# Attention and FFN layer: values matmuls in pairs of key tiles, the constant rows' matmuls ahead of them, TensorE's loop over six batches

**Profile.** One profiled execution on the slowest core, in us unless ns is written; L12 is line 12 of the kernel. 1 busy time (PEld: TensorE's weight loads), 2 busy tenths in 40 slices (PEclk: granted clock), 3 DMA queues, 4 the chain that ended last, 5 costly groups with the idle time before them and its releaser, 6 DMA issues.

```text
span 1805.3 us, 33056 instructions
## 1 busy us (share of the span) xinstructions
PE 1684.1 (93%) x9512; PEld 1102.3 (61%) x9512; DVE 1248.4 (69%) x2422; ACT 1119.1 (62%) x2122; POOL 1394.9 (77%) x903
## 2 busy tenths in 40 slices
PE   5777999999999999999999999999998999999986
PEld 4434666665665666666566656656666665666654
DVE  4665777776776777677777767767776776777644
ACT  1345667666666766566676666667665666666653
POOL 0255988887898788689878878987886898688883
PEclk9998999999999999999999999999999999999999
DMA  4554455444545544544554455455444445445300
GB/s 107 95 105 91 89 114 117 87 98 99 111 98 108 115 89 98 99 105 100 111 99 99 97 105 110 101 105 119 87 99 96 108 100 108 90 100 102 72 24 24
DMA packets 117135, 175.12 MB, mean 97 GB/s; under 512 B 18240, under 2 KB 54720, under 8 KB 116928
## 3 DMA queue, kind: packets, MB, share of 16 engines
q1 hardware_dynamic: 116928, 172.62, 45.8%
HBM read 53.02 MB, written 16.78 MB: 39 GB/s over the span
## 4 chain that ended last, share of the span: by engine, by line
PE 74%; issue 7%; DMA 7%; POOL 6%; DVE 4%; ACT 2%; SPq 0%; POOLq 0%; ACTq 0%; DVEq 0%
PE ps_f L696 14%; PE ps_st L621 12%; PE ps_s L600 12%; PE ps_pv L636 11%; PE ps_f L710 10%; DMA g_stack<-c_rows 7%; PE ps_m L667 3%; PE ps_m L647 3%; POOL hid_lo L447 2%; PE ps_m L678 2%; PE ps_m L567 2%; POOL tile_sum L417 2%; DVE row_neg L1003 1%; POOL tile_sum L413 1%; ACT c_rows L801 1%
## 5 line engine op out<-in xcount | busy, mean ns | idle before, releaser
L1003 DVE TENSOR_REDUCE row_neg<-ps_s 128x1 f32<-128x512 f32 x1024 | 692.1, 681 | 321.8 <-PE ps_s L600 314.6
L821 ACT ACTIVATE probs<-ps_st 128x512 f32<-128x512 f32 x1024 | 600.7, 599 | 302.0 <-PE ps_st L621 301.0
L417 POOL TENSOR_TENSOR tile_sum<-tile_sum,probs 128x1024 f32<-128x1024 f32 x256 | 607.2, 2389 | 9.8 <-ACT probs L821 9.7
L621 PE MATMUL ps_st<-g_stack,k_stack 100*128 100x512 f32 x1024 | 454.1, 444 | 25.8 <-issue 25.5
L600 PE MATMUL ps_s<-k_stack,g_stack 98*128 98x512 f32 x1024 | 421.6, 413 | 49.9 <-DMA g_stack<-c_rows 24.2
L696 PE MATMUL ps_f<-x_t,gu_hi 128*128 128x512 f32 x1536 | 424.0, 399 | 6.4 <-DVE tanh_g L1050 3.8
L413 POOL TENSOR_TENSOR tile_sum<-probs 128x1024 f32<-128x1024 f32 x128 | 303.3, 2391 | 97.2 <-ACT probs L821 71.7
L696 PEld LDWEIGHTS ps_f<-x_t,gu_hi 128*128 128x128 f32 x1536 | 287.2, 189 | 80.0 <-DVE tanh_g L1050 6.7
L621 PEld LDWEIGHTS ps_st<-g_stack,k_stack 100*128 100x128 f32 x1024 | 196.2, 192 | 222.7 <-issue 136.4
L636 PE MATMUL ps_pv<-probs,x_v 128*32 128x512 f32 x2048 | 276.7, 613 | 0.0
L600 PEld LDWEIGHTS ps_s<-k_stack,g_stack 98*128 98x128 f32 x1024 | 200.2, 196 | 98.7 <-issue 46.4
(11 more groups left out here) (113 smaller groups left out, 1650.8 us busy)
## 6 DMA issues: line engine op xcount, KB each, us to landing
k_stack<-xt SPq DMA_DIRECT2D x256, 128.0 KB, 2.5
g_stack<-gt_hi SPq DMA_DIRECT2D x128, 256.0 KB
x_a<-in_L_attn_x SPq DMA_DIRECT2D x32, 512.0 KB, 6.1
k_stack<-xt SPq DMA_DIRECT2D x256, 64.0 KB, 2.2
g_stack<-gt_lo SPq DMA_DIRECT2D x64, 256.0 KB
x_v<-in_L_attn_x SPq DMA_DIRECT2D x64, 256.0 KB, 4.6
x_r<-in_L_attn_x SPq DMA_DIRECT2D x32, 512.0 KB, 5.7
out_x<-x SPq DMA_DIRECT2D x32, 512.0 KB, 2.7
```

The lines of the kernel that those rows point to most:

```text
L417: nc.gpsimd.tensor_tensor(total, total, probs[:, here % RING, heads, :], ALU.add).then_inc(add_done, 1)
L621: mm(ps_st[:, j % 2, :], k_stack[0:ROWS, slot, k * P:(k + 1) * P], g_stack[0:ROWS, slot, :], start=True, stop=True).then_inc(st_ready, 1)
L821: nc.scalar.activation(probs[:, here % RING, j, :], ps_st[:, j % 2, :], ACT.Exp).then_inc(exp_done, 1)
L1003: v.tensor_reduce(row_neg[:, g, j, q:q + 1], ps_s[:, q % 2, :], AX.X, ALU.max, negate=True).then_inc(max_done, 1)
```

**Starting point.**

| what | value |
|---|---|
| time, median of 3 runs | 1810.45 us (1803.89 to 1812.93) |
| the profiled execution | 1807.13 us, span 1805.3 us |
| TensorE matmul busy | 1684.1 us (93%), 9512 matmuls |
| TensorE in 156 us of the steady loop (from 748 us) | 150.72 us busy, clock 1.00 |
| VectorE, ScalarE, GpSimd busy | 1248.4 us (69%), 1119.1 us (62%), 1394.9 us (77%) |
| values matmuls (L636) | 276.7 us busy, 2048 instructions |
| DMA queue of the kernel | 45.8% of 16 engines' span |

**Reference program.**

```python
xh = x.reshape(b, s, H, DH)
q = lowrank(xh, Uq, Vq, bq); k = lowrank(xh, Uk, Vk, bk); v = lowrank(xh, Uv, Vv, bv)
scores = einsum('bqhd,bkhd->bhqk', q, k) / DH ** 0.5
attn = softmax(scores, axis=-1)
x = layernorm(x + einsum('bhqk,bkhd->bqhd', attn, v).reshape(b, s, D))
h = silu(x @ (w_gate / 127).T) * (x @ (w_up / 127).T)
x = layernorm(x + h @ (w_down / 127).T)
```

**Modification.**

`values` runs in every second block over two key tiles, 16 matmul instructions instead of 8 (a float32 matmul is two): the first pair in blocks with i % 4 == 3, the second with i % 4 == 1, ahead of `prob_sums`. `probs` holds four key tiles, indexed by the key tile itself, and the waits of its writers follow. `make_c` moves from the end of block i % 4 == 1 to the place ahead of the second values call, and ScalarE copies the constant rows ahead of the sums; their DMA is issued in the same block. The attention copy moves from block i % 4 == 0 to the end of i % 4 == 1. TensorE's loop holds six batches and turns 4 times instead of 9, with 8 batches peeled instead of 5; the loops of the other engines stay.

```diff
-LAG_PV = 9
+LAG_PV = (11, 13)
+LAG_V = 6
+    PE_PEEL = 4 + (NB - 4) % (2 * RING)
+    PE_TRIPS = (NB - PE_PEEL) // (2 * RING)
-        probs = sb("probs", [P, RING, GH, SEQ])
+        probs = sb("probs", [P, T, GH, SEQ])
...
 load_v:
-                wait(sp, pv_done, (b.u(g) - 1) * T)
+                wait(sp, pv_done, (b.u(g) - 1) * 2)
 blocks of SyncE:
+                    if i % 4 == 1 and (b := at(s, i, LAG_G)):
+                        spread_c(b, i // 4)
                     if i % 4 == 2:
-                        if b := at(s, i, LAG_G + 1):
-                            spread_c(b, i // 4)
...
-            MISC = [("x", 0, LAG_TX), ("x1t", 0, LAG_X1T), ("g", 1, LAG_G), ("sum", 1, LAG_SUM), ("c", 1, LAG_G), ("sumt", 2, LAG_SUMT),
+            MISC = [("x", 0, LAG_TX), ("x1t", 0, LAG_X1T), ("g", 1, LAG_G), ("c", 1, LAG_G), ("sum", 1, LAG_SUM), ("sumt", 2, LAG_SUMT),
...
-            def values(s, i):
-                b, v = at(s, i, LAG_PV), (i - LAG_PV) % BLOCKS
+            def values(s, i, pair):
+                b = at(s, i, LAG_PV[pair])
                 if not b:
                     return
-                g, k = v // 4, v % 4
-                here = (2 * b.r + g) * 4 + k
-                pe.wait_ge(exp_done, b.u(g) * (GH * T) + (k + 1) * GH)
-                if k == 0:
+                g = (i - LAG_PV[pair]) % BLOCKS // 4
+                pe.wait_ge(exp_done, b.u(g) * (GH * T) + (2 * pair + 2) * GH)
+                if pair == 0:
                     pe.wait_ge(xv_loaded[g], b.n * 16 + 16)
                     wait(pe, attn_copied, b.u(g))
-                for j in range(GH):
-                    h = g * GH + j
-                    last = mm(ps_pv[BLK * j:BLK * (j + 1), 0, :], x_v[:, k, h * DH:(h + 1) * DH],
-                              probs[:, here % RING, j, :], start=(k == 0), stop=(k == T - 1))
+                for k in (2 * pair, 2 * pair + 1):
+                    for j in range(GH):
+                        h = g * GH + j
+                        last = mm(ps_pv[BLK * j:BLK * (j + 1), 0, :], x_v[:, k, h * DH:(h + 1) * DH],
+                                  probs[:, k, j, :], start=(k == 0), stop=(k == T - 1))
                 last.then_inc(pv_done, 1)
 blocks of TensorE:
                     scores(s, i, 2)
-                    values(s, i)
+                    if i % 4 == 3:
+                        values(s, i, 0)
                     if i % 4 == 1:
+                        make_c(s, i)
+                        values(s, i, 1)
                         prob_sums(s, i)
...
                     half_ffn(s, i, 1, general)
-                    if i % 4 == 1:
-                        make_c(s, i)
...
-                for s in range(2, PEEL):
+                for s in range(2, PE_PEEL):
                     blocks(Step(s), general)
-                with pe.Fori(0, TRIPS) as trip:
-                    for c in range(RING):
-                        blocks(Step(PEEL + c, trip), general)
+                with pe.Fori(0, PE_TRIPS) as trip:
+                    rings = trip * 2
+                    for c in range(2 * RING):
+                        blocks(Step(PE_PEEL + c, rings), general)
 exps of ScalarE:
                 if j == 0:
-                    wait(act, pv_done, u * T + k - 2)
+                    wait(act, pv_done, (u - 1) * 2 + k // 2 + 1)
                 if j % 2 == 0:
-                    wait(act, add_done, u * (2 * (T - 1)) + (2 * k - 2 * (T - 1) if k < 3 else 0) + j // 2 + 1)
-                nc.scalar.activation(probs[:, here % RING, j, :], ps_st[:, j % 2, :], ACT.Exp).then_inc(exp_done, 1)
+                    wait(act, add_done, (u - 1) * (2 * (T - 1)) + 2 * (max(k, 1) - 1) + j // 2 + 1)
+                nc.scalar.activation(probs[:, k, j, :], ps_st[:, j % 2, :], ACT.Exp).then_inc(exp_done, 1)
 blocks of ScalarE:
                     if i % 4 == 1:
+                        copy_c(s, i)
                         copy_sums(s, i)
...
-                    if i % 4 == 0:
-                        copy_attention(s, i)
                     exps(s, i, 3)
                     if i % 4 == 1:
-                        copy_c(s, i)
+                        copy_attention(s, i)
```

More of the change, by code:

```diff
@@ L150, in build @@
         mid_sb = small("mid_sb", [BLK, H, DH + 1])
-        assert at_byte <= RING * GH * tile_bytes
+        assert at_byte <= T * GH * tile_bytes
         k_stack = sb("k_stack", [P, RING * GH, SEQ], F32R)
@@ L357, in blocks @@
                         spread_g(b, i // 4)
+                    if i % 4 == 1 and (b := at(s, i, LAG_G)):
+                        spread_c(b, i // 4)
                     if i % 4 == 2:
-                        if b := at(s, i, LAG_G + 1):
-                            spread_c(b, i // 4)
-                        if b := at(s, i, LAG_PV - 3):
-                            load_v(b, (i - LAG_PV + 3) % BLOCKS // 4)
+                        if b := at(s, i, LAG_V):
+                            load_v(b, (i - LAG_V) % BLOCKS // 4)
                         if i == 6:
@@ L412, in add_tiles @@
                     wait(pool, sum_ready, u)
-                    nc.gpsimd.tensor_tensor(total, probs[:, (here - 1) % RING, heads, :], probs[:, here % RING, heads, :],
+                    nc.gpsimd.tensor_tensor(total, probs[:, 0, heads, :], probs[:, 1, heads, :],
                                             ALU.add).then_inc(add_done, 1)
@@ L416, in add_tiles @@
                     pool.wait_ge(add_done, u * (2 * (T - 1)) + 2 * (k - 2) + pair + 1)
-                    nc.gpsimd.tensor_tensor(total, total, probs[:, here % RING, heads, :],
+                    nc.gpsimd.tensor_tensor(total, total, probs[:, k, heads, :],
                                             ALU.add).then_inc(add_done, 1)
@@ L538, in sum_low_weights @@
                 mm(ps_f[0:1, 0, 0:1], lo_max[:, 1:2], sum_into[:, 0:1], start=False, stop=True).then_inc(flag_mm, 1)
-            MISC = [("x", 0, LAG_TX), ("x1t", 0, LAG_X1T), ("g", 1, LAG_G), ("sum", 1, LAG_SUM), ("c", 1, LAG_G), ("sumt", 2, LAG_SUMT),
+            MISC = [("x", 0, LAG_TX), ("x1t", 0, LAG_X1T), ("g", 1, LAG_G), ("c", 1, LAG_G), ("sum", 1, LAG_SUM), ("sumt", 2, LAG_SUMT),
                     ("neg", 3, LAG_NEG), ("proj", 3, LAG_PROJ),
-                    ("x", 4, LAG_TX), ("g", 5, LAG_G), ("sum", 5, LAG_SUM), ("c", 5, LAG_G),
+                    ("x", 4, LAG_TX), ("g", 5, LAG_G), ("c", 5, LAG_G), ("sum", 5, LAG_SUM),
                     ("sumt", 6, LAG_SUMT), ("neg", 7, LAG_NEG), ("x1t", 7, LAG_X1T), ("proj", 7, LAG_PROJ)]
@@ L814, in exps @@
                 u = b.u(g)
-                here = (2 * b.r + g) * 4 + k
                 act.wait_ge(st_ready, u * (GH * T) + k * GH + j + 1)
                 if j == 0:
-                    wait(act, pv_done, u * T + k - 2)
+                    wait(act, pv_done, (u - 1) * 2 + k // 2 + 1)
                 if j % 2 == 0:
-                    wait(act, add_done, u * (2 * (T - 1)) + (2 * k - 2 * (T - 1) if k < 3 else 0) + j // 2 + 1)
-                nc.scalar.activation(probs[:, here % RING, j, :], ps_st[:, j % 2, :], ACT.Exp).then_inc(exp_done, 1)
+                    wait(act, add_done, (u - 1) * (2 * (T - 1)) + 2 * (max(k, 1) - 1) + j // 2 + 1)
+                nc.scalar.activation(probs[:, k, j, :], ps_st[:, j % 2, :], ACT.Exp).then_inc(exp_done, 1)
             def copy_attention(s, i):
-                if b := at(s, i, LAG_PV + 3):
-                    g = (i - LAG_PV - 3) % BLOCKS // 4
-                    act.wait_ge(pv_done, b.u(g) * T + T)
+                if b := at(s, i, LAG_PV[1]):
+                    g = (i - LAG_PV[1]) % BLOCKS // 4
+                    act.wait_ge(pv_done, b.u(g) * 2 + 2)
                     wait(act, proj_ready, b.u(g) - 1)
```

**Predicted.** The prediction took TensorE, busy 93% of the span, to bound the kernel. Its terms summed as 1810 - 36 + 46 + 29 - 14 - 17 = 1818 us, range 1776 to 1850 us.

**Effect.** The kernel now needs 2.4% more time.

The kernel after the change takes 1851.97 us (median of 4 runs, 1848.11 to 1854.59) against 1809.64 us before: a ratio of 1.024 with a 95% interval of 1.0203 to 1.0278, so it is slower by 42 us. The profiled execution has a span of 1852.8 us, against 1805.3 us.

What follows compares the result with a forecast made beforehand.

Steps and rivals of the forecast that it cites:

- TensorE bounds the kernel, so what shortens or idles its stream shows in the time: Whole kernel: TensorE is busy 93% of the span, nearly all of its steady loop, so its stream sets the time.
- Fewer switches save 36 us: Values calls: 128 fewer separate stretches, 4 of 8 per batch, at an estimated 0.28 us each, save 36 us.
- The constant rows' matmuls wait until VectorE has read gt_lo out of their PSUM bank, 46 us: Behind the third score, where the constant rows' matmuls move: 0.72 us lost in each of 64 groups, 46 us.
- The next block's first key score waits for the third exponential, 29 us: After blocks i%4 == 2, without their 1.2 us of values: 0.45 us lost 64 times, 29 us.
- Two waits should come back: TensorE would wait for gt_lo's read-out at the constant rows, 46 us, and for the third exponential, 29 us.
- way to the other side: Engines slide against each other so neither new wait appears: 1743 us; half the waits, about 1780 us; chance of faster 0.34.
- The loop's turns, 14 us: TensorE's loop of six batches turns 4 times, not 9; at 2.8 us per turn 14 us go.
- Earlier constant rows, 17 us back: Constant rows leave some 1.5 us sooner, against a mean wait of 0.87 us: about 17 of 24.2 us go.

**Why the prediction had the direction and missed the size.**

The forecast was 1818 us, 8 us slower, within 1776 to 1850 us; measured were 1852 us, 42 us slower, just outside. The main cause of the measured outcome is the pairing of the values calls: alone, with the constant rows and the loop as before, it made the kernel 59 us slower (ratio 1.0323, 1.0271 to 1.0375). The calls of one key tile in every block were TensorE's filler while other engines read out PSUM, exponentiated, and moved the constant rows; taken out of half of the blocks (0, 2, 4 and 6 of the eight of a batch), they left TensorE waiting for these. The constant rows' move alone cost 19 us more, and the long loop alone gave back 28 us; the three add up to 50 us, near the 42 us measured together.

**TensorE bounds the kernel, so what shortens or idles its stream shows in the time: right.** TensorE's busy time even fell, from 1684.1 to 1678.0 us, while the span grew by 47.5 us: the change is one of waits.

**Fewer switches save 36 us: right.** In block 4, where no wait came in, a dropped call shortened the block by 1.16 us, and a call of double length is longer by 0.86 us (values to sums 1.74 us against 0.88 us). Four times 0.30 us in each of 32 batches is 38 us. Around a lone call the trace shows the score ahead of it taking 0.33 us to the next start and the key score behind it 0.34 us, where both take 0.24 us between other scores. The Trainium skill ("TensorEngine Tiling (Array Packing)", Key Properties) says that a change of the tiling mode drains TensorE. The trace fits that at the way in: the values matmuls write 32 columns each and the scores 128, and the change costs about 0.1 us. The way out says less, since a key score behind the transposes, which fill all 128 columns, takes 0.32 us too.

**The constant rows' matmuls wait until VectorE has read gt_lo out of their PSUM bank, 46 us: right.** They came 0.79 us late in each group, 51 us; the waits show 39.1 us as idle, the rest is the drain of the matmul before.

**The next block's first key score waits for the third exponential, 29 us: right in size.** Blocks 2 and 6 show 0.48 us each, 31 us. It could not be had back by itself: with ScalarE's order changed so that the exponential came in time, the wait went and the time stayed (1.0196, 1.0169 to 1.0223, against 1.024), as TensorE then waited for later exponentials and for the constant rows' DMA (24.0 to 37.6 us). In these blocks a TensorE that runs through faster only reached the next wait.

**"Two waits should come back": this step failed, as four came back.** The forecast looked at the blocks where the constant rows moved and at i % 4 == 2, and not at the other blocks that lost a call, i = 0 and i = 4. In block 0 the values call had stood between the transposes of x and those of x1, which share a PSUM bank, and just covered the read-out of the first. Without it the x1 transposes start 1.33 us instead of 0.24 us after the score ahead of them: 1.09 us per batch, 35 us in all. Block 4 lost its call without a wait, but so it runs ahead of VectorE, and the first two matmuls of block 5 are 0.39 us late per batch, 12 us. These two are 47 us, and the forecast missed by 34 us. With one key tile put back into blocks 0 and 4, both waits vanished and the kernel took 1834.29 us (1.0124, 1.0075 to 1.0173). The forecast's way to the other side, that neither of its two waits appears, did not come about either: both came in full.

**The loop's turns, 14 us: too small.** The forecast took 2.8 us of idle time for each of five turns. The long loop alone made the kernel 28 us faster (0.9846, 0.9798 to 0.9894). The idle time at the turns fell by 18.4 us between 250 and 1650 us, from 25.2 us in 8 to 6.8 us in 3, and the waits for the constant rows' DMA in the same stretch fell with it, from 15.7 to 6.6 us. A third part is the clock, which is in the last section. The Trainium skill ("Runtime: NRT & Kernel Launch", Instruction fetch mechanics) says that a taken branch to code outside the fetched window has to wait for that code. The trace agrees in that TensorE stands still for about 2.8 us at each turn, for no event that the profile shows; that it was the fetch, no run here shows.

**Earlier constant rows, 17 us back: about right.** In the kernel after, the wait ahead of the scores of block 7 is 0.52 us shorter per batch, 17 us. The forecast had the rows leave 1.5 us sooner; their matmuls start 2.7 us sooner in the block, but SyncE, which first issues the transfers of gt_hi and gt_lo, starts theirs 1.58 us behind ScalarE's copy instead of 0.02 us, so that 1.1 us are left. The move alone gave more: block 7 fell by 0.96 us per batch, 31 us, so that the move with its new wait cost 19 us and not the 29 us that the two terms of the forecast make.

In sum, per batch and over 32 batches, worked out from the distances between TensorE's starts before and after: switches -38 us, gt_lo +51, read-out ahead of x1 +35, exponentials +31, VectorE at block 5 +12, constant rows -17, turns of the loop -19 (the step from block 7 to block 0 fell from 1.87 to 1.29 us), smaller steps, most of them at the FFN, -6: 49 us, against 47.5 us between the two spans.

**What to carry to other kernels.**

A call that only seems to cost switches may be the filler that hides another engine's latency. Before work is merged or moved out of a stretch of the busiest engine, go through every stretch that loses it, and look how far its next instruction's inputs lie ahead: here an instruction that never showed idle time started 0.06 us behind its release, the same distance as where it does wait, and so had no slack at all. Then check what comes right behind a wait that would be cured, since curing it gains only the distance to the next one.

**What was not expected of the hardware.**

A turn of TensorE's loop can cost more than its idle time, as the granted clock may fall there. First the timeline of a turn of the kernel before, then the windows around it (from and to in us, length, TensorE's busy us and matmuls, granted clock, DMA share, GB/s):

```profile
743.70 0.79 PE L621 MATMUL ps_st<-g_stack,k_stack 100*128 100x512 f32 x1 [3.66 <-issue]
744.28 0.63 PE L600 MATMUL ps_s<-k_stack,g_stack 98*128 98x512 f32 x1
744.71 0.41 PE L710 MATMUL ps_f<-wd_hi,hid_hi 128*128 128x256 f32 x1
...
747.27 0.63 PE L621 MATMUL ps_st<-g_stack,k_stack 100*128 100x512 f32 x1
```

```profile
735.00:742.00 7.00, 4.95 (x36) 1.00 0.05 12
742.00:749.00 7.00, 5.30 (x21) 0.51 0.02 4
749.00:756.00 7.00, 7.00 (x46) 1.00 0.37 89
```

TensorE stood idle for 3.66 us, the clock fell to its lower level (1.2 GHz, from 2.4 GHz), and the twelve FFN matmuls behind the turn took 2.56 us. At the turn at 903.55 us, with 2.51 us of idle time, the clock stayed at 1.00 and they took 1.38 us. Of the eight turns between 250 and 1650 us four show the longer time, 2.50 to 2.56 us; with the loop of six batches alone it is one of three (2.38 us). The idle time does not tell the two kinds apart: with only the constant rows' matmuls moved ahead, seven of eight turns show it, one of them behind 2.35 us of idle time.

That is a part of what five turns fewer gave, 28 us by the medians (19 to 37 us). Per batch the step at the turn itself fell by 0.69 us (22 us in 32 batches), the steps of block 0 behind it, where the clock shows, by 0.24 us (8 us), and the step with the wait for the constant rows' DMA by 0.25 us (8 us); other steps grew by 0.28 us (9 us). Why the waits for the constant rows get fewer with the turns was not tried.
